# First layer's edge stage written out item by item, implied waits left out, three product buffers

### What does this kernel compute?

```python
q = (feat @ Wq.T + bq).reshape(n, H, HD)      # n 3125, H 8, HD 32
k = (feat @ Wk.T + bk).reshape(n, H, HD)
v = (feat @ Wv.T + bv).reshape(n, H, HD)
score = jnp.einsum('ehd,ehd->eh', q[edge_dst], k[edge_src])
score = jnp.clip(score / math.sqrt(HD), -10.0, 10.0)
smax = jax.ops.segment_max(score, edge_dst, num_segments=n)
ex = jnp.exp(score - smax[edge_dst])
den = jax.ops.segment_sum(ex, edge_dst, num_segments=n)
alpha = ex / den[edge_dst]
wv = jax.ops.segment_sum(alpha[:, :, None] * v[edge_src], edge_dst, num_segments=n)
```

### Which lines change?

SyncE, ScalarE, TensorE and VectorE get their instructions of this stage written out for all 232 items, as GpSimd had them: register offsets and register wait values become constants. The semaphores' head starts (`sem_inc`) go, and waits that another wait implies are left out (for example VectorE's wait for `summed` before it weighs, which `exped` implies). Products go through three buffers instead of two. Gathers stay two per item; `pool.wait_ge(weighted, ...)` means the same as before.

```diff
--- before.py
+++ after.py
@@ -133,25 +133,13 @@
         turn(done, r, n - done)
 
 
-def ringed(eng, n, ring, steps):
+def written(n, steps):
 
     depth = len(steps) - 1
-    steps = [s if s else (lambda t, r, i: None) for s in steps]
-
-    def turn(base, i, r, limit):
+    for r in range(-depth, n):
         for j, step in enumerate(steps):
-            d = r + depth - j
-            if d >= 0 and d < limit:
-                step(base + d, d % ring, i + d // ring)
-
-    for r in range(-depth, 0):
-        turn(0, 0, r, n)
-    whole = n // ring - 1
-    with eng.Fori(0, whole) as i:
-        for r in range(ring):
-            turn(i * ring, i, r, n)
-    for r in range(n - whole * ring):
-        turn(whole * ring, whole, r, n - whole * ring)
+            if step and 0 <= r + depth - j < n:
+                step(r + depth - j)
 
 
 class Kit:
@@ -705,7 +693,7 @@
         minus_p, one_col, warm = ph.sb("minus_p", [P, 1]), ph.sb("one_col", [P, 1]), ph.sb("warm", [P, 1])
         hot_t = k.h[:, 0:SH, C:2 * C]
         hot = k.h[:, SH:SH + S, C:2 * C]
-        prod = k.h[:, SH + S:SH + S + 4, C:2 * C].rearrange("p (a s) c -> p a s c", s=2)
+        prod = k.h[:, SH + S:SH + S + 6, C:2 * C].rearrange("p (a s) c -> p a s c", s=2)
         score = ph.sb("score", [P, S, 2 * HEADS0])
         out_rows = ph.sb("out_rows", [P, S, 2, W])
         cleared, consts = ph.sem("cleared"), ph.sem("consts")
@@ -720,19 +708,10 @@
 
         @block.sync
         def _(sp):
-            def load(b, slot):
-                sp.dma_start(dst_row[:, slot, :], item_rows(k.dst_rows, 4 * b, 4)).then_inc(row_in[slot], 16)
-
-            for slot in range(BATCHES):
-                load(slot, slot)
-            turns, over = divmod(ITEMS // 4 - BATCHES, BATCHES)
-            with sp.Fori(0, turns) as i:
-                for slot in range(BATCHES):
-                    sp.wait_ge(hot_t_made, i * RING + (4 * slot + 4 + SH))
-                    load(i * BATCHES + (BATCHES + slot), slot)
-            for slot in range(over):
-                sp.wait_ge(hot_t_made, turns * RING + 4 * slot + 4 + SH)
-                load(turns * BATCHES + BATCHES + slot, slot)
+            for b in range(ITEMS // 4):
+                if b >= BATCHES:
+                    sp.wait_ge(hot_t_made, 4 * (b - BATCHES) + 4)
+                sp.dma_start(dst_row[:, b % BATCHES, :], item_rows(k.dst_rows, 4 * b, 4)).then_inc(row_in[b % BATCHES], 16)
 
         @block.gpsimd
         def _(pool):
@@ -740,7 +719,7 @@
             for t in range(ITEMS):
                 r = t % RING
                 if t >= RING:
-                    pool.wait_ge(weighted, S + t - RING + 1)
+                    pool.wait_ge(weighted, t - RING + 1)
                 for s in range(2):
                     nc.gpsimd.indirect_dma_start(rows[:, r, s, :], None, k.kv_table,
                                                  bass.IndirectOffsetOnAxis(ap=k.src_of[:, 2 * t + s:2 * t + s + 1], axis=0)
@@ -750,111 +729,106 @@
 
         @block.scalar
         def _(act):
-            act.sem_inc(hot_t_made, SH)
-            act.sem_inc(exped, S)
-            act.sem_inc(hot_made, S)
-
-            def one_hot_t(t, r, i):
-                act.wait_ge(row_in[r // 4], (i + 1) * 16)
-                act.wait_ge(q_made, free(t))
-                act.activation(hot_t[:, r % SH, :], dst_row[:, r // 4, r % 4 * 256:(r % 4 + 1) * 256], ACT.Abs,
+            def one_hot_t(t):
+                if t % 4 == 0:
+                    act.wait_ge(row_in[t // 4 % BATCHES], (t // RING + 1) * 16)
+                if t >= SH:
+                    act.wait_ge(q_made, t - SH + 1)
+                act.activation(hot_t[:, t % SH, :], dst_row[:, t // 4 % BATCHES, t % 4 * 256:(t % 4 + 1) * 256], ACT.Abs,
                                bias=minus_p[:, 0:1]).then_inc(link_a, 1)
                 act.wait_ge(link_a, t + 1)
-                act.activation(hot_t[:, r % SH, :], hot_t[:, r % SH, :], ACT.Relu, bias=one_col[:, 0:1], scale=-1.0
+                act.activation(hot_t[:, t % SH, :], hot_t[:, t % SH, :], ACT.Relu, bias=one_col[:, 0:1], scale=-1.0
                                ).then_inc(hot_t_made, 1)
 
...
-            def exps_and_one_hot(t, r, i):
-                exps(t, r, i)
-                one_hot(t, r, i)
+            def exps_and_one_hot(t):
+                exps(t)
+                one_hot(t)
 
             act.wait_ge(consts, 2)
             act.activation(warm[:], one_col[:], ACT.Exp)
-            ringed(act, ITEMS, RING, [one_hot_t, None, None, None, None, None, exps_and_one_hot])
+            written(ITEMS, [one_hot_t, None, None, None, None, None, exps_and_one_hot])
...
         @block.tensor
         def _(pe):
-            pe.sem_inc(q_made, SH)
-            pe.sem_inc(summed, S)
-
-            def q_of_edges(t, r, i):
-                n = pe.value_load(k.item_tile[0:1, bass.ds(t, 1)], min_val=0, max_val=TILES - 1)
-                pe.wait_ge(hot_t_made, ready(t, SH))
-                pe.wait_ge(multiplied, free(t))
+            def q_of_edges(t):
+                n = pe.value_load(k.item_tile[0:1, t:t + 1], min_val=0, max_val=TILES - 1)
+                pe.wait_ge(hot_t_made, t + 1)
+                if t >= S:
+                    pe.wait_ge(multiplied, t - S + 1)
                 for s in range(2):
-                    mm = nc.tensor.matmul(psq[r % S][:, s * C:(s + 1) * C], hot_t[:, r % SH, s * P:(s + 1) * P],
+                    mm = nc.tensor.matmul(psq[t % S][:, s * C:(s + 1) * C], hot_t[:, t % SH, s * P:(s + 1) * P],
                                           row(k.h, n, 0, C), start=True, stop=True)
                 mm.then_inc(q_made, 1)
 
-            def sums(t, r, i):
-                pe.wait_ge(weighted, ready(t, S))
-                pe.wait_ge(exped, ready(t, S))
-                pe.wait_ge(hot_made, ready(t, S))
-                pe.wait_ge(added, free(t))
+            def sums(t):
+                pe.wait_ge(weighted, t + 1)
+                pe.wait_ge(hot_made, t + 1)
+                if t >= S:
+                    pe.wait_ge(added, t - S + 1)
                 for s in range(2):
-                    mm = nc.tensor.matmul(pso[r % S][:, 0:W], hot[:, r % S, s * P:(s + 1) * P], out_rows[:, r % S, s, :],
+                    mm = nc.tensor.matmul(pso[t % S][:, 0:W], hot[:, t % S, s * P:(s + 1) * P], out_rows[:, t % S, s, :],
                                           start=(s == 0), stop=(s == 1))
                 mm.then_inc(summed, 1)
 
-            ringed(pe, ITEMS, RING, [q_of_edges] + [None] * 6 + [sums])
+            written(ITEMS, [q_of_edges] + [None] * 6 + [sums])
 
         @block.vector
         def _(dve):
             v = nc.vector
             v.memset(one_col[:], 1.0).then_inc(consts, 1)
             v.tensor_scalar(minus_p[:], k.iota_p[:], -1.0, None, ALU.mult).then_inc(consts, 1)
-            for s in (multiplied, reduced, clipped, weighted, added):
-                dve.sem_inc(s, S)
-
-            def multiply(t, r, i):
-                dve.wait_ge(gathered[r], (i + 1) * 32)
-                dve.wait_ge(q_made, ready(t, SH))
-                dve.wait_ge(reduced, t + S - 1)
-                v.tensor_tensor(prod[:, r % 2], psq[r % S][:, 0:2 * C].rearrange("p (s c) -> p s c", s=2), rows[:, r, :, 0:C], ALU.mult
+
+            def multiply(t):
+                dve.wait_ge(gathered[t % RING], (t // RING + 1) * 32)
+                dve.wait_ge(q_made, t + 1)
+                if t >= 3:
+                    dve.wait_ge(reduced, t - 2)
+                v.tensor_tensor(prod[:, t % 3], psq[t % S][:, 0:2 * C].rearrange("p (s c) -> p s c", s=2), rows[:, t % RING, :, 0:C], ALU.mult
                                 ).then_inc(multiplied, 1)
 
-            def reduce(t, r, i):
-                dve.wait_ge(multiplied, ready(t, S))
-                dve.wait_ge(exped, free(t))
-                v.tensor_reduce(score[:, r % S, :].rearrange("p (s g) -> p s g", s=2), prod[:, r % 2].rearrange("p s (g d) -> p s g d", d=HD0), AX.X, ALU.add
+            def reduce(t):
+                dve.wait_ge(multiplied, t + 1)
+                v.tensor_reduce(score[:, t % S, :].rearrange("p (s g) -> p s g", s=2), prod[:, t % 3].rearrange("p s (g d) -> p s g d", d=HD0), AX.X, ALU.add
                                 ).then_inc(reduced, 1)
 
-            def clip(t, r, i):
-                dve.wait_ge(reduced, ready(t, S))
-                v.tensor_scalar(score[:, r % S, :], score[:, r % S, :], 10.0, -10.0, ALU.min, ALU.max).then_inc(clipped, 1)
-
-            def weigh(t, r, i):
-                dve.wait_ge(summed, free(t))
-                dve.wait_ge(exped, ready(t, S))
-                e = out_rows[:, r % S, :, C:W].rearrange("p s (h o) -> p s h o", o=1).to_broadcast([P, 2, HEADS0, HD0])
-                v.tensor_tensor(out_rows[:, r % S, :, 0:C].rearrange("p s (h d) -> p s h d", d=HD0),
-                                rows[:, r, :, C:2 * C].rearrange("p s (h d) -> p s h d", d=HD0), e, ALU.mult
+            def clip(t):
```

(46 more changed lines are left out.)

### What does the profiler show before the change?

The page is one execution under the profiler, slowest core; times in us unless marked ns, Lnnn a source line. Parts: engine busy times, 40 slices in busy tenths (PEclk is TensorE's granted clock), DMA queues, the critical chain, the costliest instruction groups (busy, mean ns, idle before and its releaser), DMA issues. The chain is left out here.

```text
span 5023.9 us, 73144 instructions
## 1 busy us (share of the span) xinstructions
PE 3647.7 (73%) x18686; PEld 2881.7 (57%) x18687; DVE 2782.7 (55%) x7241; ACT 2019.1 (40%) x6637; POOL 2042.8 (41%) x2092
## 2 busy tenths in 40 slices
PE   6677767796999467787768677877725555676995
PEld 3455555585888346566545566655624343456885
DVE  4466766746122456776566676665746565773112
ACT  0466666521222136677633566666311100021221
POOL 0566555100222025666611466664066666201221
PEclk9788888896999769999888799998857777877998
DMA  2556655353778756676633677664354443304556
GB/s 82 175 175 181 177 177 176 92 157 86 268 260 279 245 210 207 207 227 200 178 123 118 210 215 233 206 181 125 116 170 148 140 126 105 94 27 153 181 184 221
DMA packets 353503, 858.98 MB, mean 171 GB/s; under 512 B 52389, under 2 KB 162828, under 8 KB 344588
## 3 DMA queue, kind: packets, MB, share of 16 engines
q0 software_dynamic: 144384, 455.22, 30.5%
q1 hardware_dynamic: 208780, 399.80, 23.8%
HBM read 770.02 MB, written 84.81 MB: 170 GB/s over the span
## 5 line engine op out<-in xcount | busy, mean ns | idle before, releaser
L1867 POOL DMA_INDIRECT h<-h_table,src_of x944 | 922.2, 977 | 1046.3 <-PE ps L1905 511.0
L1881 PE MATMUL ps<-h,gat_layer_hot 128*128 128x261 f32 (+1 forms) x3136 | 891.1, 434 | 327.8 <-DVE h L2119 89.3
L1881 PEld LDWEIGHTS ps<-h,gat_layer_hot 128*128 128x128 f32 x3136 | 633.3, 212 | 498.7 <-issue 238.6
L2141 DVE TENSOR_TENSOR acc<-acc,ps 128x522 f32 (+1 forms) x696 | 419.6, 603 | 413.6 <-PE ps L1881 203.9
L745 POOL DMA_INDIRECT edges_rows<-kv_table,src_of x464 | 457.7, 986 | 422.6 <-DVE edges_out_rows L844 170.0
L1970 ACT ACTIVATE h<-h,gat_shared 128x128 f32<-128x128 f32 x1872 | 582.6, 389 | 8.6 <-issue 7.4
L1867 POOL DMA_INDIRECT x<-h_table,src_of x448 | 435.0, 971 | 230.8 <-issue 107.6
L1881 PE MATMUL ps<-x,gat_layer_hot 128*128 128x261 f32 (+1 forms) x1504 | 427.8, 433 | 138.5 <-issue 53.1
L1032 ACT ACTIVATE acc<-ps,moe_experts_b 128x256 f32<-128x256 f32 (+1 forms) x512 | 201.2, 444 | 614.1 <-PE ps L982 585.6
L1881 PEld LDWEIGHTS ps<-x,gat_layer_hot 128*128 128x128 f32 x1504 | 303.4, 212 | 219.5 <-issue 102.0
L982 PE MATMUL ps<-moe_experts_turned,moe_experts_w 128*128 128x256 f32 (+1 forms) x2048 | 403.1, 355 | 5.2 <-DMA moe_experts_w<-in_L_ffn_W 5.2
(11 more groups left out here) (379 smaller groups left out, 5950.7 us busy)
## 6 DMA issues: line engine op xcount, KB each, us to landing
moe_experts_w<-in_L_ffn_W SPq DMA_DIRECT2D x128, 1024.0 KB
gat_layer_hots<-hot_table SPq DMA_DIRECT2D x174, 562.0 KB
hot_table<-acc SPq DMA_DIRECT2D x58, 562.0 KB
h<-h_table,src_of POOLq DMA_INDIRECT x944
edges_dst_row<-dst_rows SPq DMA_DIRECT2D x58, 256.0 KB
acc<-src_rows SPq DMA_DIRECT2D x58, 256.0 KB
acc<-dst_rows SPq DMA_DIRECT2D x58, 256.0 KB
h_table<-h SPq DMA_DIRECT2D x10, 1280.0 KB
```

The lines of the kernel that those rows point to most:

```text
L1867: nc.gpsimd.indirect_dma_start(g.rows(t, e, 0, W), None, g.table, bass.IndirectOffsetOnAxis(ap=k.src_of[:, 2 * t + e:2 * t + e + 1], axis= ...
L1881: mm = nc.tensor.matmul(k.ps[t % S * PIECES + p][:, 0:PIECE], hot[:, t % HOTS, e, :], g.rows(t, e, p * PIECE, (p + 1) * PIECE), start=(e = ...
L2141: v.tensor_tensor(acc, acc, k.psum[:, t % S * PIECES:t % S * PIECES + PIECES, 0:PIECE], ALU.add).then_inc(added, 1)
```

### How fast was the old version?

| | before |
|---|---|
| device time, median of 3 | 5015.79 us |
| the profiled execution's own time | 5025.66 us |
| span of the profiled execution | 5023.9 us |
| busy over the span | PE 73%, DVE 55%, POOL 41%, ACT 40% |
| edge stage, 200 to 900 us: busy of each 100 us, from window to window | PE 69.92 to 72.68, DVE 66.75 to 70.81, ACT 65.11 to 67.83, POOL 58.89 to 62.03 |
| the same windows: granted TensorE clock, DMA share, GB/s | 0.78 to 0.86, 0.59 to 0.62, 174 to 182 |
| gather L745, all 464 | 986 ns each |
| first gather starts at | 143.34 us |
| a later attention layer, written out already, 2100 to 2400 us: VectorE's add L2141 idle for "issue" | 1.3 us |

### Did it help?

Faster: a run takes 0.69% less time than it did.

The changed kernel took 4984.84 us, the median of ten runs (4975.52 to 4990.91), against 5021.12 us (5008.99 to 5024.77) for the kernel before in ten runs on the same chip: ratio 0.9931, 95% interval 0.992 to 0.9942.

The account below looks back on a forecast made before the run. With loop stops gone, GpSimd's gather issue was to bound the edge stage: from 143.3 us, 597 us of gathers, 5.6 memset, 15 to 20 tail, ending about 763 instead of 927.9; 5015.8 - 165 = 4851 us, range 4818 to 4905.

Parts of the forecast that it names:

- the turns of the loop: First layer's edge stage: VectorE's idle time every twelve items or so, 104.7 us before its add, was read as loop jumps.
- the whole gain of 165 us: First layer's edge stage: without loops the last weighing falls at about 763 us instead of 927.9, all showing at the end.
- a later attention layer: Later attention layers, already straight code: VectorE's add lost only 1.3 us of 300 to "issue" there.
- the one stop before an add: First layer's edge stage: VectorE stands idle 4.54 us in the row shown, between bursts of about twelve items.
- The pace between stops: First layer's edge stage: GpSimd's issue sets the pace, two gathers per item in 2.57 us; 464 x 1.286 = 597 us.
- a memset of 5.6: First layer's edge stage: 5.6 us for a memset, added to the gathers' 597 us.
- The tail from the last gather to the last weighing: End of the edge stage: landing and the pipeline's depth add 15 to 20 us after the last gather at 746 us.
- The third buffer and the spared waits: Edge stage: third product buffer and left-out waits take nothing off a burst without gaps; given no gain.
- The rival in the prediction: Edge stage: late gathers or late code keep items at 3.4 us or more, some 5035 us; chance of slower 0.03.

### Why was the prediction wrong?

**The main cause.** The stage is limited by a cycle of stops that the change does not remove, worth 131.4 us of GpSimd's time after it. While GpSimd issues indirect gathers every 1.25 us, the semaphore increments of TensorE's matmuls arrive late. VectorE and ScalarE, which wait for them, stop; the ring of gathered rows fills, GpSimd stands still, about 2 us later the held increments come in one bunch, and all starts over. The runs that show it: the changed kernel without the gathers took 4737.44 us, against 4965.46 us for the kernel before on that chip, with VectorE busy 100 of 100 us. With GpSimd kept busy by memsets in their place it took 4757.36 us in one run (4969.89 before). With full gathers spaced to 1.48 us it took 4910.34 us, 39 us less than the changed kernel's 4949.08 on the same chip, though GpSimd then issues more slowly; the increments came promptly (nine in ten within 0.11 us of the end of a group of their matmuls, against medians of 3.4 and 2.1 us in the changed kernel) and the standstills of over 1.5 us were gone. With a shorter pause, which left the gathers 1.25 us apart, 32 standstills were back and the ratio to the kernel before was 0.996.

**The step that failed** is the reading of VectorE's stops as "the turns of the loop, twelve items long, whose jump costs VectorE, ScalarE and TensorE some us each". It was inferred from idle time that the profile labels "issue" (no cause shown) and from stops said to come every twelve items or so. With the gathers left out, the kernel with loops took 4740.36 us and the written one 4737.44 us; in the looped one, too, VectorE was busy 100 of 100 us from 200 to 600 us. So the loops cost at most some 3 us there, where I had put the whole gain of 165 us on them. The trace of before would have ruled this out. From 200 to 900 us VectorE stood still for over 1 us before an add 40 times, about once in five items, and these adds fall on all twelve places of the loop's turn, one to six on each. The matmuls that its waiting adds needed had ended a median 8.2 us earlier (51 cases), as in the changed kernel (8.1 us, 23 cases). Nor did straight code speak for the reading: I had used that a later attention layer, written out already, showed 1.3 us of "issue" in 300 before its add, but the same add waited 33.1 us there for "remote", the label of the one stop before an add that I had shown from the trace of before.

**The pace between stops was right, the stops were not removed.** I had summed 464 gathers at 1.286 us from 143.3 us, plus a memset of 5.6, to a last gather at 746 us. It came at 875.3 us, and GpSimd's standstills of over 1.5 us sum to 131.4 us in between; 875.3 - 131.4 = 744. The term that was missing is those 131 us. Before the change they were 160.3 us from 200 us on. The tail from the last gather to the last weighing, put at 15 to 20 us, was 24 us. That the stage could run at 1.286 us a gather without stops is shown by no run: gathers 1.25 us apart always had them.

**Where the 36 us came from.** The standstills became fewer and shorter (42 to 38; 160.3 to 131.4 us), and the bunches of held increments went from 41 of 4.6 to 34 of 6.1: more work is done per cycle. Since without gathers both forms take the same time, the gain exists only beside the gathers. That the engines get further before each stop is my reading; a loop's turn that costs more while gathers run is not excluded, as no run had loops and spaced gathers. Which of the removed loops and waits brings the gain was not isolated. The third product buffer does not: 4952.09 us with two, 4949.08 with three. Nor is the gain's size fixed: the ratio of the changed kernel to that before was 0.9931 on one chip and 0.9957 on another, and with two buffers 0.9985 on a third (no run of the changed kernel there).

**The third buffer and the spared waits** were given nothing in the sum. For the buffer the runs agree; for the waits no run tells.

**The rival in the prediction,** late gathers or late code that straight code makes worse, did not come true: the kernel got faster. In the changed kernel VectorE's stops end with TensorE's increments (a recorded one stands 0.3 us or less before 20 of 21 adds that came over 1 us late, and before 28 of 34 such multiplies), and fetching a quarter of the bytes (4955.38 us, ratio 0.9978) leaves the stops. The instruction queues' share was 0.3% of the span before and after.

**What stays open** is what holds the increments. It needs dense gathers, not bytes and not a busy GpSimd. Whether it is the gathers' 128 rows each or their completions (16 packets of 4 bytes each) was not told apart. The gathers' own packets do not fall behind: counting 80 packets to a gather, the last one starts a median 2.3 us after the gather's issue ends at 1.25 us per gather, and 2.2 us at 1.48. The bunches begin a median 0.5 us before the last packet of the last gather ends. The Trainium skill, "TensorE: Matmul & The Clock Gate", section "The cost: per-tile semaphore tail", says that the increments of matmuls on packed tiles are written one after another, at 26.3 ns each by its fit. An estimate from that figure for seven increments is 0.2 us. The trace shows another size: the bunches have one per 0.06 us, and the adds that VectorE stood waiting for started a median 8.1 us after their matmuls' recorded end, in 23 cases from 200 to 900 us; with the gathers out it was 0.67 us, in three. So queueing of that kind alone does not account for the delay.

### What carries over to other kernels?

When an engine's idle time is put down to "remote" (a release that the profile can't put down to an instruction) or "issue", look up the very instruction it waits for, by counting, before a cause is named: if the producer's record ended long before, the increment was late, and rewriting the waiting engine's code won't help. Before stops are put down to a loop, count at which items they fall. A stage with a cycle of stops must be tested by taking the suspect away (here the gathers) rather than by dividing its idle time among likely causes. And an engine whose dense issue sets off stops elsewhere can be better off slower: gathers 0.23 us further apart were worth 0.8% of this kernel, on the one chip where both were run.

### What did the runs show that I had not expected?

- Increments of finished matmuls were held for up to some 11 us and then came in bunches, mostly 0.06 us apart, in the kernel before and after alike. A page shows this only as "remote" or "issue" idle time of the engines that wait.
- The step between 1.25 and 1.48 us per gather: 32 standstills of over 1.5 us with 117.7 us at the one, none at the other (from 200 us on), at about the same GB/s (179 to 190 and 197 to 201).
- TensorE's clock falls as well. In the changed kernel the granted clock of the stage's 100 us windows was 0.80 to 0.84, with 34 stretches of 0.5, for instance from 532 to 542 us, after TensorE had stood still since 528.8 us. In that stretch a group of four matmuls took 2.07 us instead of 1.03, half speed (1.2 GHz of 2.4). In the spaced run the windows had 0.95 to 0.98, without gathers 1.00 (200 to 600 us).
- The same kernel differs from chip to chip by 1% (4965 to 5021 us), and so does the size of a gain that lives on timing.
